# A transformer block on one core: order of loads and first blocks, expert biases as two rounded rows, loops written out

## The diff under test

- Self-attention: the transfers of the next quad's keys and values are issued behind the store of the unit before, where they stood ahead of it.
- Output and query projection: at the start the attention output of block 1 is loaded first, then the residual rows; VectorE makes the low part of block 1 in the middle of the residual of block 0, and ScalarE makes the high part without a wait for the small loads.
- Shared feed-forward: at the start GpSimd sets its constants ahead of the bias add; ScalarE, not VectorE, rounds the bias row; VectorE makes the low bias row between two tiles of the residual, normalizes the first half before the statistics of the second, and takes the low parts of the transposed rows before it splits block 1.
- Experts: the bias product is made of fp32r operands. The biases stand as a rounded row and a row of the rest (partitions 0 to 7 and 32 to 39), the one-hot is repeated for both, and a single product of 40 rows stands in for that of 8.
- The loops over blocks are written out.

```diff
--- before.py
+++ after.py
@@ -128,7 +128,7 @@
 
             body(0, 0, False)
             body(0, 1, False)
-            with engine.Fori(1, NBLK // 2 - 1) as i:
+            for i in range(1, NBLK // 2 - 1):
                 body(i, 0, False)
                 body(i, 1, False)
             body(NBLK // 2 - 1, 0, False)
@@ -220,7 +220,7 @@
                     pool.wait_ge(k_high, b + 1)
                     pool.tensor_tensor(kt_l[:, b], kt[:, b], kt_h[:, b].bitcast(F32), ALU.subtract).then_inc(k_low, 1)
                 rsqrt(1)
-                with pool.Fori(2, NBLK) as n:
+                for n in range(2, NBLK):
                     rsqrt(n)
 
             @block.vector
@@ -616,9 +616,9 @@
                     for w in range(UPB):
                         if not begins(i, w):
                             reciprocals(*unit_before(i, w))
-                        load_ahead(i, w, last)
                         if not begins(i, w):
                             store(*unit_before(i, w))
+                        load_ahead(i, w, last)
                         if not last or w < BPB:
                             sp.wait_ge(item_done, items(i, w, item(i, w, KT - 1, HEADS - 1) + 1))
                             load_q(i * UPB + (w + 4), w % 4, w % BPB)
@@ -1051,10 +1051,11 @@
                     load_a(n, slot)
                     load_x(n, slot)
 
+                load_a(1, 1)
                 load_x(0, 0)
+                load_x(1, 1)
                 sp.dma_start(ident[:], eye).then_inc(small_loaded, 16)
                 sp.dma_start(bq_sb[:], bq_cols).then_inc(small_loaded, 16)
-                load(1, 1)
 
                 def store_x1(i, u):
                     sp.wait_ge(resid_done, count(i, u, TPB, TPB))
@@ -1078,7 +1079,7 @@
 
                 body(0, 0, False)
                 body(0, 1, False)
-                with sp.Fori(1, NBLK // 2 - 2) as i:
+                for i in range(1, NBLK // 2 - 2):
                     body(i, 0, False)
                     body(i, 1, False)
                 for i in range(NBLK // 2 - 2, NBLK // 2):
@@ -1094,7 +1095,7 @@
             def _(pool):
                 pool.memset(minus_half[:], -0.5).then_inc(consts, 1)
                 pool.wait_ge(consts, 1)
-                with pool.Fori(0, NBLK) as n:
+                for n in range(0, NBLK):
                     pool.wait_ge(eps_added, n + 1)
                     pool.tensor_tensor(rstd[:], var_eps[:], minus_half[:], ALU.pow).then_inc(rstd_done, 1)
 
@@ -1112,6 +1113,7 @@
                     dve.tensor_tensor(a_l[:, u], raw, a_h[:, u].bitcast(F32), ALU.subtract).then_inc(a_low, 1)
 
                 def residual(i, u):
+
                     dve.wait_ge(x_loaded[u], i * 16 + 16)
                     if not (isinstance(i, int) and i == 0):
                         dve.wait_ge(x1_stored[u], i * 16)
@@ -1121,6 +1123,8 @@
                         if t:
                             dve.wait_ge(resid_done, count(i, u, TPB, t))
                             dve.bn_stats(stats[:, t - 1], x1[:, u, t - 1]).then_inc(stats_done, 1)
+                        if first(i, u) and t == 1:
+                            split(0, 1)
                     dve.wait_ge(resid_done, count(i, u, TPB, TPB))
                     dve.bn_stats(stats[:, TPB - 1], x1[:, u, TPB - 1]).then_inc(stats_done, 1)
 
@@ -1168,7 +1172,6 @@
 
                 split(0, 0)
                 residual(0, 0)
-                split(0, 1)
                 dve.wait_ge(small_loaded, 32)
                 norm(0, 0)
                 residual(0, 1)
@@ -1812,15 +1815,15 @@
                         if not final_pair(i):
                             add_bias(i + 1, u)
 
-                pool.wait_ge(bo_loaded, 16)
-                add_bias(0, 0)
                 pool.memset(bias_rows[:].bitcast(F32), 0.0).then_inc(consts, 1)
                 pool.memset(ones_rows[:].bitcast(F32), 0.0).then_inc(consts, 1)
                 pool.memset(minus_half[:], -0.5).then_inc(consts, 1)
                 pool.wait_ge(consts, 3)
                 for row in (0, 32):
                     pool.memset(ones_rows[row:row + 1].bitcast(F32), 1.0).then_inc(consts, 1)
-
+                pool.wait_ge(consts, 5)
+                pool.wait_ge(bo_loaded, 16)
+                add_bias(0, 0)
                 pool.wait_ge(consts, 5)
                 pool.wait_ge(w_loaded, 5 * 16)
                 rsqrt(0, 0, 0)
@@ -1941,18 +1944,16 @@
 
                 residual(0, 0, range(2))
                 residual_stats(0, 0, 0)
-                residual(0, 0, range(2, TPB))
-                residual_stats(0, 0, 1)
-                norm(0, 0, 0)
-                norm(0, 0, 1)
-                dve.wait_ge(w_loaded, 5 * 16)
-                dve.wait_ge(consts, 3)
-                dve.tensor_copy(bias_rows[0:1], bias_raw[:]).then_inc(bias_high, 1)
+                residual(0, 0, (2,))
                 dve.wait_ge(bias_high, 1)
                 dve.tensor_tensor(bias_rows[32:33], bias_raw[:], bias_rows[0:1].bitcast(F32), ALU.subtract)\
                    .then_inc(bias_low, 1)
+                residual(0, 0, (3,))
+                norm(0, 0, 0)
+                residual_stats(0, 0, 1)
+                norm(0, 0, 1)
+                transposed(0, 0, range(TPB))
                 split(0, 1)
-                transposed(0, 0, range(TPB))
                 blocks(dve, body)
 
             @block.scalar
@@ -1990,6 +1991,9 @@
                             split(i + 1, u)
 
                 act.sem_inc(a_high, 1)
+                act.wait_ge(w_loaded, 5 * 16)
+                act.wait_ge(consts, 3)
+                act.activation(bias_rows[0:1], bias_raw[:], ACT.Copy).then_inc(bias_high, 1)
                 split(0, 1)
                 transposed(0, 0, range(TPB))
                 blocks(act, body)
@@ -2125,7 +2129,9 @@
         slot_f, slot_i = sb("slot_f", [P, MT]), sb("slot_i", [P, MT], I32)
         over, past = sb("over", [P, E, 8]), sb("past", [P, TILES, E])
         expert_f, expert_i = sb("expert_f", [P, TILES]), sb("expert_i", [P, TILES], I32)
-        chosen, chosen_all = sb("chosen", [P, TILES]), sb("chosen_all", [E, TILES, P])
+
+        BIAS_ROWS = 32 + E
+        chosen, chosen_all = sb("chosen", [P, TILES]), sb("chosen_all", [BIAS_ROWS, TILES, P], F32R)
         payload, blank, slots = sb("payload", [P, MT, 4]), sb("blank", [P, TILES, 4], I32), sb("slots", [P, TILES, 4])
         acc = sb("acc", [P, TILES, D])
         h_in = sb("h_in", [P, RING, D])
@@ -2133,7 +2139,7 @@
         xt = sb("f_xt", [P, 2, DC, P])
         w12 = sb("f_w12", [P, E, DC, D])
         w3 = sb("f_w3", [P, E, HC, D])
-        bias_sb = sb("f_bias", [E, 2 * D])
+        bias_raw, bias_rows = sb("f_bias", [E, 2 * D]), sb("f_bias_rows", [BIAS_ROWS, 2 * D], F32R)
         gamma_all, beta_all = sb("f_gamma_all", [P, HF]), sb("f_beta_all", [P, HF])
         ident = sb("f_identity", [P, P])
         gated = sb("f_gated", [P, RING, HF])
@@ -2163,6 +2169,7 @@
         rstd_done, normed, scaled, z_ready, zt_in_psum, zt_copied, down_done, lessened, acc_done, scattered = (
             sem(n) for n in ("rstd_done", "normed", "scaled", "z_ready", "zt_in_psum", "zt_copied", "down_done",
                              "lessened", "acc_done", "scattered"))
+        bias_high, bias_low = sem("bias_high"), sem("bias_low")
         stats_seen = sem("stats_seen")
         SMALL = 8
 
@@ -2180,7 +2187,7 @@
                 sp.dma_start(before_sb[:], before).then_inc(small_loaded, 16)
                 sp.dma_start(gamma_all[:], gamma.partition_broadcast(P)).then_inc(small_loaded, 16)
                 sp.dma_start(beta_all[:], beta.partition_broadcast(P)).then_inc(small_loaded, 16)
-                sp.dma_start(bias_sb[:], bias).then_inc(small_loaded, 16)
+                sp.dma_start(bias_raw[:], bias).then_inc(small_loaded, 16)
                 sp.wait_ge(consts, 1)
                 sp.dma_start(slot_table.rearrange("(p j) c -> p j c", p=P), blank[:].bitcast(F32)).then_inc(blanked, 16)
                 sp.wait_ge(h_gathered[MT - 1], 16)
@@ -2224,11 +2231,12 @@
                 pool.memset(blank[:], NO_ROW).then_inc(consts, 1)
                 pool.memset(minus_half[:], -0.5).then_inc(consts, 1)
                 pool.memset(ones_sb[:], 1.0).then_inc(consts, 1)
+                pool.memset(bias_rows[:].bitcast(F32), 0.0).then_inc(consts, 1)
                 pool.wait_ge(idx_done, 5)
                 for m in range(MT):
                     pool.indirect_dma_start(h_sel[:, m], None, h_rows,
                                             bass.IndirectOffsetOnAxis(row_idx[:, m:m + 1], axis=0)).then_inc(h_gathered[m], 16)
-                pool.wait_ge(consts, 3)
+                pool.wait_ge(consts, 4)
                 pool.wait_ge(blanked, 16)
                 pool.wait_ge(placed, 4)
                 for m in range(MT):
@@ -2369,7 +2377,11 @@
                 dve.tensor_copy(expert_i[:], expert_f[:]).then_inc(mapped, 1)
```

(18 more changed lines are left out.)

## What the kernel has to compute

```python
x = x + self_attention(layernorm(x), w_qkv, w_out)        # 16 heads of 32, blocks of keys merged
x = x + cross_attention(layernorm(x), ctx, ctx, mask, Wq, bq, ..., Wo, bo)
x = x + feed_forward(layernorm(x), ...)

def feed_forward(x):
    x1 = x @ sw1.T + sb1
    x2 = x @ sw2.T + sb2
    sh = _ln(silu(x1) * x2, s_ln_g, s_ln_b)
    shared_out = sh @ sw3.T + sb3
    x_moe = x[index_b, index_t]                            # 1024 rows
    ...
    top1_idx = argmax(expert_scores + exp_bias)
    ...
    h1 = x_moe @ ew1[e].T + eb1[e];  h2 = x_moe @ ew2[e].T + eb2[e]
    z = _ln(silu(h1) * h2, sel_ln_g, sel_ln_b)
    expert_out = z @ ew3[e].T + eb3[e]                     # e = top1_idx
    return shared_out.at[index_b, index_t].set(shared_out[...] * shared_w + expert_out * expert_w)
```

## Where the time went without the edit

| | before |
|---|---|
| time, median of 3 runs | 3191.76 us (3189.4 to 3193.19) |
| profiled execution, own time | 3194.97 us |
| its span | 3193.2 us |
| mean granted TensorE clock | 0.951 |
| busy: PE / PEld / DVE | 2951.4 / 1737.4 / 2083.3 us |
| busy: ACT / POOL | 1606.3 / 1741.3 us |
| busy from 3100 to 3180 us: PE / POOL / DVE | 76.22 / 51.59 / 27.28 us |

### One profiled run, no edit

How to read it: one execution, slowest core, us unless ns; L and a number is a source line. 1 busy time by engine, 2 the same in 40 slices (tenths; PEclk the granted TensorE clock), 3 DMA queues, 4 the chain that set the end, 5 groups by cost and what they waited for, 6 DMA issues and landing times. The chain is left out here.

```text
span 3193.2 us, 42220 instructions
## 1 busy us (share of the span) xinstructions
PE 2951.4 (92%) x15254; PEld 1737.4 (54%) x15254; DVE 2083.3 (65%) x3801; ACT 1606.3 (50%) x2996; POOL 1741.3 (55%) x746
## 2 busy tenths in 40 slices
PE   8999799999999999999999999969969996999398
PEld 5878355545455455455554554438845554777333
DVE  4332677777777777777777777535629895776322
ACT  2222167666667666666666666722227672222110
POOL 0000179888979788889898888810021102433265
PEclk9999599999999999999999999989979998999589
DMA  7454754555565665655555645346566552442621
GB/s 227 174 184 155 188 106 97 123 126 126 116 130 113 129 134 108 141 115 128 120 123 120 142 103 127 82 136 194 173 152 157 139 143 90 150 174 85 218 70 36
DMA packets 179385, 427.40 MB, mean 134 GB/s; under 512 B 30045, under 2 KB 51454, under 8 KB 156092
## 3 DMA queue, kind: packets, MB, share of 16 engines
q1 hardware_dynamic: 154614, 279.05, 30.1%
q0 software_dynamic: 24288, 145.27, 22.0%
q10 hardware_dynamic: 288, 0.52, 0.1%
HBM read 180.67 MB, written 118.79 MB: 94 GB/s over the span
## 5 line engine op out<-in xcount | busy, mean ns | idle before, releaser
L825 DVE TENSOR_REDUCE part_max<-ps_s 128x1 f32<-128x512 f32 x2048 | 1271.6, 683 | 407.6 <-PE ps_s L713 407.5
L925 ACT ACTIVATE probs<-ps_st 128x512 f32<-128x512 f32 x2048 | 1057.9, 602 | 530.9 <-PE ps_st L732 479.5
L660 POOL TENSOR_TENSOR added<-added,probs 128x2048 f32<-128x2048 f32 x251 | 1167.5, 4651 | 71.1 <-ACT probs L925 48.3
L732 PE MATMUL ps_st<-q_stack,k_stack 98*128 98x512 f32 x2048 | 868.1, 427 | 34.0 <-ACT probs L925 32.6
L713 PE MATMUL ps_s<-k_stack,q_stack 96*128 96x512 f32 x2048 | 826.6, 410 | 16.9 <-DMA k_stack<-k_lo 16.9
L732 PEld LDWEIGHTS ps_st<-q_stack,k_stack 98*128 98x128 f32 x2048 | 387.2, 190 | 550.4 <-ACT probs L925 397.0
L743 PE MATMUL ps_pv<-probs,v_sb 128*32 128x512 f32 x4096 | 552.8, 612 | 0.0
L713 PEld LDWEIGHTS ps_s<-k_stack,q_stack 96*128 96x128 f32 x2048 | 397.0, 194 | 108.9 <-DVE part_max L825 28.4
L668 POOL DMA_DIRECT2D probs<-probs x128 | 111.3, 869 | 203.0 <-PE ps_pv L743 198.4
L743 PEld LDWEIGHTS ps_pv<-probs,v_sb 128*32 128x32 f32 x4096 | 81.0, 108 | 163.5 <-ACT probs L925 136.7
L660 POOL TENSOR_TENSOR added<-probs 128x2048 f32<-128x2048 f32 x32 | 146.6, 4581 | 28.6 <-ACT probs L925 28.6
(11 more groups left out here) (279 smaller groups left out, 3589.8 us busy)
## 6 DMA issues: line engine op xcount, KB each, us to landing
probs<-probs POOLq DMA_DIRECT2D x128, 1024.0 KB, 6.9
q_stack<-q_hi SPq DMA_DIRECT2D x64, 256.0 KB, 5.2
k_stack<-k_hi SPq DMA_DIRECT2D x64, 256.0 KB, 6.1
xq_stack<-q_parts SPq DMA_DIRECT2D x32, 512.0 KB, 4.9
q_parts<-k_stack SPq DMA_DIRECT2D x60, 256.0 KB, 4.0
x_in<-in_x_rows SPq DMA_DIRECT2D x8, 1024.0 KB, 7.2
q_hi<-qk_h_out SPq DMA_DIRECT2D x8, 1024.0 KB
q_lo<-qk_l_out SPq DMA_DIRECT2D x8, 1024.0 KB
```

What stands on the lines that cost most here:

```text
L660: pool.tensor_tensor(added[:, w % 2], left, probs[:, k % RING], ALU.add).then_inc(added_up, 1)
L732: pe.matmul(ps_st[:, n % BANKS], k_stack[0:TOP, w // BPB, j, k * P:(k + 1) * P], q_stack[:, w % 4, j], start=True, stop=True).then_inc(ite ...
L825: dve.tensor_reduce(part_max[:, s:s + 1], ps_s[:, (w * SLOTS + s) % BANKS], AX.X, ALU.max)\
L925: act.activation(probs[:, k % RING, j], ps_st[:, n % BANKS], ACT.Exp, scale=SCALE).then_inc(item_used, 1)
```

## On the chip

New time over old: 0.9818, so faster.

The changed kernel takes 3132.61 us (median of 4 runs, 3130.21 to 3135.77) against 3190.58 us of the kernel before on the same chip: the ratio is 0.9818, with a 95% interval of 0.9805 to 0.983. The forecast was 3171 us, with a range of 3158 to 3183; the gain is 58 us where 21 were forecast. The profiled execution spans 3128.1 us, with a mean granted clock of 0.958 (before 0.951).

What follows compares the result with a forecast made beforehand. TensorE was taken to bound the kernel, busy 2951.4 of 3193.2 us. Gains of 11 (experts), 5 (projection seam) and 5 (feed-forward seam) sum to 21 us, which from 3191.8 gives 3171 us, range 3158 to 3183.

Steps and rivals of the forecast that it cites:

- self-attention, 0 us: Self-attention: TensorE's one key-load wait, 16.9 us, precedes any moved load; later loads have units to spare; 0 us expected.
- The prediction's way to a slower end: Self-attention: later key loads delay query loads or hit accumulating transfers; 1 us in each of 32 units, about 3202 us; slower 0.03.
- Experts, 11 us: Experts stage: bias products fall from 36.4 to 14.7 us, TensorE sheds about 22 us, half taken: minus 11 us.
- Projection seam, 5 us: Output and query projection start: TensorE's 4.9 us wait for block 1's low part goes, minus 5 us.
- Feed-forward seam, 5 us: Feed-forward start: cast and split leave the path of TensorE's 9.2 us wait for the first low part, minus 5 us.
- Loops written out, 0 us: Loops over blocks, written out: taken to change the time by 0 us.

## Looking back

### Why the prediction was wrong

The main cause of the measured gain is the moved statement in the self-attention: the loads of the next keys, values and weights are issued behind the store of the unit before instead of ahead of it. Ahead of it they held up GpSimd's accumulating transfers, for which ScalarE waits, and TensorE for ScalarE. The move alone, made on the kernel before, took the time from 3189.6 to 3152.2 us (37.5 us); with only the move undone, the changed kernel took 3172.0 us instead of 3132.6. The forecast was a gain of 21 us, and 58 us were measured.

**The step that failed: self-attention, 0 us.** The prediction argued that the key loads have units to spare until the keys are needed, and that TensorE waits only once for a key load, at the start. Both are so, and neither is the question. A load also takes room from what runs beside it. The self-attention works in units of 512 queries and four heads; ScalarE writes a unit's probabilities into a ring of 8 slots, and GpSimd adds up some slots by transfers of 1 MB. In 12 units of the kernel before, six key loads of 256 KB were issued within some 5 us ahead of the unit's last accumulating transfer. In the unit that was followed in detail the slot that this transfer reads came free 9.8 us after its issue; in the changed kernel the same transfer landed after 7.6 us. ScalarE waited for the slot 2.8 to 3.2 us in each of the 12 units, and TensorE for ScalarE 1.4 to 1.8 us. TensorE's wait for ScalarE's probabilities was 32.6 us before and is 9.0 us after; ScalarE's own wait for these transfers between 480 and 2040 us fell from 44.6 to 6.3 us. With the key loads of the kernel before made a sixteenth in size, but issued at the old place and in the old number, the self-attention became 31.8 us shorter, against 37.7 with the move alone, and the 12 waits were gone: it is the bytes that cost, not the place in SyncE's queue. That all transfers end on the same 16 DMA engines and interleave there, whichever engine issues them, is what the Trainium skill states (DMA: Bandwidth & Descriptors, section Issuing engines are not separate DMA queues); the trace agrees, with a DMA share of 0.98 in the 10 us up to the transfer before and 0.63 after. That these engines are what the loads and the transfer compete for, and not the memory behind them, was not isolated.

**The collision was named, but on the wrong side.** The prediction's way to a slower end was that the moved loads, late in a unit, could collide with the accumulating transfers of the probabilities. The collision was there already, in the kernel before, and the move removed it. The waits list of before showed it: TensorE's wait for ScalarE's probabilities, 32.6 us in 31 waits, was its first row. The forecast left that row out and never asked what ScalarE waited for.

**A wait cost more than its length.** TensorE's waits shrank by 23.6 us, and the stage by 40.3. In nine of 76 stretches of 20 us the granted clock was 0.89 to 0.97 before, and in none after; that is an estimated 14.2 us. Ahead of such a wait the products of the scores started 0.24 us apart, behind it 0.43: the two levels of the clock, 2.4 and 1.2 GHz. The lowered stretches stand behind seven of the 13 waits of TensorE from 480 to 2000 us; why not behind the other six stays open.

**Experts, 11 us: about right.** The bias products went from 36.4 to 15.9 us of TensorE, near the forecast of 14.7. The experts stage took 208.6 us in the kernel before and 203.9 us in it with the move alone, and 194.5 us in the changed kernel, 194.4 with the move undone and 195.6 in it with the loops written as loops again: 8 to 14 us, with 11.4 between the means. Of 20.5 us shed, a little over half reached the end by these means, as forecast. One place where the rest went shows: TensorE's wait for gathered rows grew from 4.9 to 10.1 us. The edit of the experts stage was not run by itself.

**Projection seam, 5 us: right in kind, a little small.** The second of TensorE's two waits for a low part of the attention output, 4.9 us, is gone. The stage is 7.7 us shorter in the changed kernel's trace, and 4.7 to 8.2 over all pairs of traces with the old and the new order. The part beyond 4.9 us was not isolated.

**Feed-forward seam, 5 us: right.** The wait for the first low parts fell from 9.2 to 5.5 us and that for the normalized rows from 15.4 to 13.5 us in total; the stage is 4.5 us shorter in the changed kernel's trace, and 3.3 to 7.1 over all pairs of traces.

**Loops written out, 0 us: right.** With the loops put back the changed kernel took 3131.2 us instead of 3132.6.

With the move undone, the rest of the change gained 17.7 us (ratio 0.9944, 0.9926 to 0.9961), where the prediction's sum for it was 21. The move's 37.5 us and these 17.7 make 55 of the 58 us. So what put the forecast outside its range is the term for the self-attention, taken at 0.

### What to carry to other kernels

A load that is early enough for its user can still be late for its neighbours: when loads are moved, look at what else is in flight where they stood and where they will stand, and at who waits for that. Follow the longest wait of the engine that bounds the kernel back one more step, to what its releaser waited for; here that led from TensorE over ScalarE to a transfer. And count a stall of TensorE at more than its length when the granted clock falls behind it.

### What was not expected of the hardware

- A transfer of 1 MB within SBUF, accumulating, had a median of 6.9 us from issue to landing. Behind six loads of 256 KB, issued within some 5 us ahead of it, the slot that it reads came free 9.8 us after its issue. Waits of ScalarE of about 3 us in 12 units and one of 5.9 us beside weight loads, passed on to TensorE and with the clock behind them, made 2% of a stage of 1777 us.
- A wait of TensorE of 1.58 us was followed by products at the lower clock level (0.63 us instead of 0.39). Not every wait was: of 13 waits of TensorE between 480 and 2000 us, twelve of them 1.4 to 1.8 us long, seven had a lowered clock behind them.
- A float32 bias product over 8 rows, a pair of 512 columns each, took 1.12 us at full clock; a single fp32r product over 40 rows, with the rounded biases and their rests, took 0.49 us.
